# Expert weights laid out per partition, full-height rests, and the closing sums moved into the experts' block

### Which function is being tuned?

```python
# x: 2048 tokens x 512; E = 64 experts, top 8, capacity 256, hidden 192
topw, topi = jax.lax.top_k(softmax(x @ router_weight.T), 8)
topw = topw / jnp.sum(topw, axis=-1, keepdims=True)
xe = zeros((64, 256, 512)).at[flat_e, pos].set(x_rep, mode='drop')   # gather by expert
gu = jnp.einsum('ech,ehf->ecf', xe, gate_up_proj)                    # 512 -> 2 x 192
g, u = jnp.split(gu, 2, axis=-1)
h = jax.nn.silu(g) * u
ye = jnp.einsum('eci,eih->ech', h, down_proj)                        # 192 -> 512
y = sum over the 8 experts of a token of ye * topw
x = _layernorm(x + y)
```

### What was edited?

Four things. The host lays gate_up out per partition, with the columns in the order gate low, up low, gate high, up high, so that one partition's share of an expert (4 x 384 floats) is one contiguous run, and the kernel reads it without rearranging columns. The 64 remaining rows of down are loaded once instead of twice; their rounded values lie in partitions 0 to 63 of a tile `w2hl` and their rests in partitions 64 to 127 of the same tile, and two tiles of the hidden rows answer to it: `twice` (the rounded rows in both halves) and `twice_l` (their rests above, zeros below). `finish` is gone: its instructions stand at the end of the experts' block, in pieces of two tiles instead of four, and each sum's pieces are loaded when the last addition into that sum is in. The products of TensorE keep their number and shapes.

```diff
-        experts(nc, gate_up, down, x2_dram, table_dram, sum_dram, ident)
-        finish(nc, sum_dram, out)
+        experts(nc, gate_up, down, x2_dram, table_dram, sum_dram, ident, out)
...
+        PER = 2
+        PARTS = TILES // PER
+        LOADS = ((0, 0), (0, 1), (0, 2), (1, 0), (1, 1), (0, 3), (1, 2), (0, 4), (1, 3), (0, 5), (1, 4), (0, 6), (1, 5),
+                 (0, 7), (1, 6), (1, 7))
...
-        w2h = sb("w2h", [P, 2, 2, D], F32R)
-        w2l = sb("w2l", [P, 2, 2, D], F32R)
+        w2h = sb("w2h", [P, 2, D], F32R)
+        w2l = sb("w2l", [P, 2, D], F32R)
+        w2hl = sb("w2hl", [P, 2, D], F32R)
...
-        def halves(w, part):
-
-            return w.rearrange("p k (a f) -> p k a f", a=2)[:, :, :, part * P:P + part * H2]
-
-        def packed(w, part):
-
-            return w[:, :, part * 2 * P:2 * P + part * 2 * H2].rearrange("p k (a f) -> p k a f", a=2)
+        def part_cols(part):
+
+            return slice(0, 2 * P) if part == 0 else slice(2 * P, W1)
...
-                sp.dma_start(w1[:, e % RAW, :, :], gate_up[e].rearrange("(k p) f -> p k f", p=P))\
+                sp.dma_start(w1[:, e % RAW, :, :], gate_up[e].rearrange("p (k f) -> p k f", k=KD))\
                     .then_inc(w1_loaded[e % RAW], 16)
...
                 sp.dma_start(w2[:, e % RAW, 0, :], down[e, 0:P, :]).then_inc(w2_loaded[e % RAW], 16)
-                for part in range(2):
-                    sp.dma_start(w2[part * H2:(part + 1) * H2, e % RAW, 1, :], down[e, P:, :])\
-                        .then_inc(w2_loaded[e % RAW], 16)
+                sp.dma_start(w2[0:H2, e % RAW, 1, :], down[e, P:, :]).then_inc(w2_loaded[e % RAW], 16)
...
+            for i, g in LOADS:
+                until_added(sp, EXPERTS - SUMS + i)
+                sp.dma_start(rows[i][:, g * PER:(g + 1) * PER, :],
+                             sum_dram[i][g * PER * P:(g + 1) * PER * P, :].rearrange("(t p) d -> p t d", p=P))\
+                    .then_inc(rows_loaded[g], 16)
+            for t in range(TILES):
+                sp.wait_ge(final, t + 1)
+                sp.dma_start(out.rearrange("b (t p) d -> (b t) p d", p=P)[t], rows[0][:, t, :]).then_inc(out_stored, 16)
+            sp.wait_ge(out_stored, 16 * TILES)
...
-                    terms = ((hh, w2h, 0), (hh, w2l, 0), (hl, w2h, 0), (rest, w2h, 1), (rest, w2l, 1))
+                    terms = ((hh[:, s, cols], w2h[:, s, :]), (hh[:, s, cols], w2l[:, s, :]), (hl[:, s, cols], w2h[:, s, :]),
+                             (twice[:, s, cols], w2hl[:, s, :]), (twice_l[:, s, cols], w2hl[:, s, :]))
...
-                    act.activation(packed(w1h[:, e % 2, :, :], part), halves(w1[:, e % RAW, :, :], part), ACT.Copy)\
-                        .then_inc(w1h_ready, 1)
+                    cols = part_cols(part)
+                    act.activation(w1h[:, e % 2, :, cols], w1[:, e % RAW, :, cols], ACT.Copy).then_inc(w1h_ready, 1)
...
-                act.activation(w2h[:, e % 2, :, :], w2[:, e % RAW, :, :], ACT.Copy).then_inc(w2h_ready, 1)
+                act.activation(w2h[:, e % 2, :], w2[:, e % RAW, 0, :], ACT.Copy).then_inc(w2h_ready, 1)
+                act.activation(w2hl[0:H2, e % 2, :], w2[0:H2, e % RAW, 1, :], ACT.Copy).then_inc(w2h_ready, 1)
...
-                act.activation(hh[P - H2:, s, CAP:], hid[P - H2:, s, CAP:], ACT.Copy).then_inc(hh_ready, 1)
-                act.activation(rest[0:H2, s, :], hid[P - H2:, s, CAP:], ACT.Copy).then_inc(hh_ready, 1)
+                act.activation(twice[P - H2:, s, :], hid[P - H2:, s, CAP:], ACT.Copy).then_inc(hh_ready, 1)
+                act.activation(twice[0:H2, s, :], hid[P - H2:, s, CAP:], ACT.Copy).then_inc(hh_ready, 1)
...
-                dve.wait_ge(w2h_ready, e + 1)
-                dve.tensor_tensor(w2l[:, e % 2, :, :], w2[:, e % RAW, :, :], w2h[:, e % 2, :, :].bitcast(F32), ALU.subtract)\
+                dve.wait_ge(w2h_ready, 2 * e + 1)
+                dve.tensor_tensor(w2l[:, e % 2, :], w2[:, e % RAW, 0, :], w2h[:, e % 2, :].bitcast(F32), ALU.subtract)\
                     .then_inc(w2l_ready, 1)
+                dve.wait_ge(w2h_ready, 2 * e + 2)
+                dve.tensor_tensor(w2hl[P - H2:, e % 2, :], w2[0:H2, e % RAW, 1, :], w2hl[0:H2, e % 2, :].bitcast(F32),
+                                  ALU.subtract).then_inc(w2l_ready, 1)
...
-                dve.tensor_tensor(rest[P - H2:, s, :], hid[P - H2:, s, CAP:], hh[P - H2:, s, CAP:].bitcast(F32),
+                dve.tensor_tensor(twice_l[0:H2, s, :], hid[P - H2:, s, CAP:], twice[P - H2:, s, :].bitcast(F32),
                                   ALU.subtract).then_inc(hl_ready, 1)
...
+    gate, up = np.split(get("L0_ffn_gate_up_proj").reshape(EXPERTS, KD, P, 2 * HID), 2, 3)
+    gate_up = np.concatenate([gate[..., :P], up[..., :P], gate[..., P:], up[..., P:]], 3)
...
-        "gate_up": get("L0_ffn_gate_up_proj"),
+        "gate_up": gate_up.transpose(0, 2, 1, 3).reshape(EXPERTS, P, KD * 2 * HID),
```

More of the change, by code:

```diff
@@ L1370, in flat, with experts @@
     return t.rearrange("p a b -> p (a b)")
-def experts(nc, gate_up, down, x2_dram, table_dram, sum_dram, ident):
+def experts(nc, gate_up, down, x2_dram, table_dram, sum_dram, ident, out):
     with ExitStack() as mem:
@@ L1398, in experts @@
         w2 = sb("w2", [P, RAW, 2, D])
-        w2h = sb("w2h", [P, 2, 2, D], F32R)
-        w2l = sb("w2l", [P, 2, 2, D], F32R)
+        w2h = sb("w2h", [P, 2, D], F32R)
+        w2l = sb("w2l", [P, 2, D], F32R)
+        w2hl = sb("w2hl", [P, 2, D], F32R)
         sg = sb("sg", [P, 2, 2 * CAP])
         hid = sb("hid", [P, 2, 2 * CAP])
-        hh = sb("hh", [P, 2, 2 * CAP], F32R)
+        hh = sb("hh", [P, 2, CAP], F32R)
         hl = sb("hl", [P, 2, CAP], F32R)
-        rest = sb("rest", [P, 2, CAP], F32R)
+        twice = sb("twice", [P, 2, CAP], F32R)
+        twice_l = sb("twice_l", [P, 2, CAP], F32R)
         ye = sb("ye", [P, YE, CJ, D])
+        rows = [sb(f"rows{i}", [P, TILES, D]) for i in range(SUMS)]
+        stt = sb("stt", [P, TILES, 6])
+        mvc = sb("mvc", [P, TILES, 2])
+        root = sb("root", [P, TILES])
+        half = sb("last_half", [P, PER])
+        shift = sb("shift", [P, TILES])
         turn_ps = [ps(f"turn{j}") for j in range(CJ)]
@@ L1436, in experts @@
         added = [sem(f"added{i}") for i in range(SUMS)]
+        rows_loaded = [sem(f"rows_loaded{i}") for i in range(PARTS)]
+        row_sums = sem("row_sums")
+        half_set = sem("half_set")
+        spread_ready = sem("spread_ready")
+        var_ready = sem("var_ready")
+        var_shifted = sem("var_shifted")
+        root_ready = sem("root_ready")
+        shift_ready = sem("shift_ready")
+        final = sem("final")
+        out_stored = sem("out_stored")
         block = mem.enter_context(nc.Block())
@@ L1461, in load_first @@
                 wait(sp, w1l_ready, 2 * (e - RAW + 1))
-                sp.dma_start(w1[:, e % RAW, :, :], gate_up[e].rearrange("(k p) f -> p k f", p=P))\
+                sp.dma_start(w1[:, e % RAW, :, :], gate_up[e].rearrange("p (k f) -> p k f", k=KD))\
                     .then_inc(w1_loaded[e % RAW], 16)
             def load_second(e):
-                wait(sp, w2l_ready, e - RAW + 1)
+                wait(sp, w2l_ready, 2 * (e - RAW + 1))
                 sp.dma_start(w2[:, e % RAW, 0, :], down[e, 0:P, :]).then_inc(w2_loaded[e % RAW], 16)
-                for part in range(2):
-                    sp.dma_start(w2[part * H2:(part + 1) * H2, e % RAW, 1, :], down[e, P:, :])\
-                        .then_inc(w2_loaded[e % RAW], 16)
+                sp.dma_start(w2[0:H2, e % RAW, 1, :], down[e, P:, :]).then_inc(w2_loaded[e % RAW], 16)
             for c in STEPS:
@@ L1503, in _ @@
                 until_added(pool, e)
+            pool.wait_ge(half_set, 1)
+            for g in range(PARTS):
+                part = slice(g * PER, (g + 1) * PER)
+                pool.wait_ge(var_ready, PER * (g + 1))
+                pool.tensor_scalar(shift[:, part], mvc[:, part, 0], -1.0, None, ALU.mult)
+                pool.tensor_scalar(root[:, part], mvc[:, part, 1], 1.0, EPS, ALU.mult, ALU.add).then_inc(var_shifted, 1)
+                pool.wait_ge(var_shifted, g + 1)
+                pool.tensor_tensor(root[:, part], root[:, part], half[:, 0:PER], ALU.pow).then_inc(root_ready, 1)
+                pool.wait_ge(root_ready, g + 1)
+                pool.tensor_tensor(shift[:, part], shift[:, part], root[:, part], ALU.mult).then_inc(shift_ready, 1)
         @block.tensor
@@ L1532, in second_product @@
                 pe.wait_ge(hh_ready, 3 * (e + 1))
-                pe.wait_ge(w2l_ready, e + 1)
+                pe.wait_ge(w2l_ready, 2 * (e + 1))
                 for j in range(CJ):
@@ L1536, in second_product @@
                     cols = slice(j * P, (j + 1) * P)
-                    terms = ((hh, w2h, 0), (hh, w2l, 0), (hl, w2h, 0), (rest, w2h, 1), (rest, w2l, 1))
-                    for n, (h, w, part) in enumerate(terms):
```

(48 more changed lines are left out.)

### What did one profiled run look like?

How to read it: one execution, slowest core, us unless ns; L and a number is a source line. 1 busy time by engine, 2 the same in 40 slices (tenths; PEclk the granted TensorE clock), 3 DMA queues, 4 the chain that set the end, 5 groups by cost and what they waited for, 6 DMA issues and landing times. The chain is left out here.

```text
span 1468.2 us, 19354 instructions
## 1 busy us (share of the span) xinstructions
PE 1157.6 (79%) x6449; PEld 771.5 (53%) x6449; DVE 1073.0 (73%) x1463; ACT 844.9 (58%) x1456; POOL 1034.3 (70%) x804
## 2 busy tenths in 40 slices
PE   6489988889797897878864108999989999989950
PEld 2234434443244443444323107998888888889840
DVE  2479979799787897879863106887878787778746
ACT  5365566546664456563332006877777777677733
POOL 1678677877999879898983443876667676667642
PEclk9578988899886899779855557999999999999985
DMA  6518224532334232433201018999999999999968
GB/s 234 138 44 253 61 69 97 144 76 45 84 75 129 62 65 51 117 101 76 58 1 57 4 53 261 308 304 295 290 295 288 290 300 295 296 288 301 288 111 326
DMA packets 126898, 243.46 MB, mean 166 GB/s; under 512 B 21568, under 2 KB 54720, under 8 KB 126160
## 3 DMA queue, kind: packets, MB, share of 16 engines
q1 hardware_dynamic: 94032, 170.83, 40.2%
q0 software_dynamic: 32768, 71.39, 20.0%
HBM read 155.72 MB, written 52.89 MB: 142 GB/s over the span
## 5 line engine op out<-in xcount | busy, mean ns | idle before, releaser
L1144 DVE TENSOR_TENSOR_SCAN hst<-hst,dbu 128x512 f32<-128x512 f32 x256 | 299.3, 1215 | 116.6 <-POOL dbu L960 88.2
L960 POOL TENSOR_TENSOR dbu<-rep,bc 128x1024 f32<-128x1024 f32 x128 | 302.1, 2362 | 69.5 <-PE y_ps L355 35.8
L1492 POOL DMA_INDIRECT sum_rows<-ye,tokens x128 | 205.2, 1603 | 126.6 <-ACT ye L1561 97.3
L355 PE MATMUL y_ps<-dbu,cs 128*32 128x512 f32 x512 | 163.7, 724 | 82.7 <-DVE dbu L1150 71.9
L1484 POOL DMA_INDIRECT xe<-x_rows,tokens x128 | 161.2, 1259 | 61.2 <-issue 37.8
L732 ACT ACTIVATE hst<-rep,small_sb 128x512 f32<-128x512 f32 x256 | 165.9, 686 | 59.5 <-DVE dbu L1150 53.9
L393 PE MATMUL ring<-wqkv,xT 128*128 128x512 f32 x384 | 180.2, 614 | 0.3 <-DVE x2T L1232 0.2
L1629 DVE TENSOR_TENSOR w1l<-w,w1h 128x1024 fp32r<-128x1024 f32 (+1 forms) x128 | 117.1, 956 | 79.7 <-ACT w1h L1578 76.4
L1059 POOL DMA_INDIRECT slot_table<-tok_i,idx_s x128 | 128.5, 1004 | 60.0 <-issue 31.6
L1524 PE MATMUL low<-xh,w1h 128*128 128x256 f32 x512 | 152.0, 297 | 17.1 <-issue 16.0
L1150 DVE TENSOR_TENSOR dbu<-hst,bc 128x1024 f32<-128x1024 f32 x128 | 156.8, 1225 | 4.4
(11 more groups left out here) (174 smaller groups left out, 2650.3 us busy)
## 6 DMA issues: line engine op xcount, KB each, us to landing
w<-in_gate_up SPq DMA_DIRECT2D x64, 768.0 KB, 19.1
rep<-made SPq DMA_DIRECT2D x256, 128.0 KB, 2.4
w<-in_down SPq DMA_DIRECT2D x64, 256.0 KB
w<-in_down SPq DMA_DIRECT2D x128, 128.0 KB
bc<-bc_rows SPq DMA_DIRECT2D x64, 128.0 KB, 3.2
rows<-sum_rows SPq DMA_DIRECT2D x8, 1024.0 KB, 12.9
sum_rows<-x2T SPq DMA_DIRECT2D x1, 4608.0 KB, 16.8
xT<-in_x_turned SPq DMA_DIRECT2D x16, 256.0 KB, 3.0
```

Of the source, the lines that this page charges most:

```text
L355: ins = pe.matmul(y_ps[rows, :], sel, dbu[:, n % WORK, g, :], start=(k == 0), stop=(k == QUADS - 1))
L960: pool.tensor_tensor(dbu[:, n % WORK, :, :], rep[:, i % 2, :, 1, :], bc[:, k, 0, :].unsqueeze(1).broadcast_to([P, 2, T]), ALU.mult).then_i ...
L1144: dve.tensor_tensor_scan(h, h, dbu[:, n % WORK, i, :], 0.0, ALU.mult, ALU.add).then_inc(scanned, 1)
L1492: pool.indirect_dma_start(sum_dram[e % SUMS], bass.IndirectOffsetOnAxis(ap=tokens[:, e, j:j + 1], axis=0), ye[:, e % YE, j, :], None, comp ...
```

### What were the times without the change?

| what | value |
|---|---|
| median of 3 runs | 1467.44 us (1465.82 to 1467.47) |
| profiled execution | 1469.99 us, span 1468.2 us |
| busy share PE / VectorE / ScalarE / GpSimd | 79 / 73 / 58 / 70 % |
| experts, 1000 to 1300 us, of each 100 us: PE / VectorE / ScalarE / GpSimd busy | 91 to 94 / 78 to 81 / 75 to 78 / 68 to 69 us |
| the same: granted TensorE clock, DMA | 1.00, share 1.07 to 1.08, 293 to 296 GB/s |
| DMA share, 1420 to 1430 us | 0.34 |
| DMA share, 1440 to 1450 us | 1.05, 388 GB/s |
| end of the span | 1468.2 us |

### What was expected?

The prediction took the DMA, its two large queues filling the engines, to bound the experts. 0.95 us x 64 = 60 us there plus 12 us at the end gave 1395 us, range 1366 to 1430.

### What happened to the run time?

The edit saved 2.9% of the run time.

The changed kernel takes 1426.16 us (median of 4 runs, 1424.39 to 1427.06), the kernel before 1467.45 us in the same comparison: a ratio of 0.971 (95% interval 0.9682 to 0.9739), some 41 us less. The profiled executions have spans of 1424.5 and 1468.2 us, 43.7 us apart.

What follows compares the result with a forecast made beforehand.

Steps and rivals of the forecast that it cites:

- The main cause: Experts' weight loads: gate_up 43.5 to 33 us, down 22 to 16.5 us of queue time, 1.0 us per expert, 60 us taken.
- the price of a packet: Weights' queue: a 1536-byte packet costs about what 2048 bytes do, 85 to 86 ns; 6144 bytes three times 86, 258 ns.
- The first step that failed: the floor: Experts' step: the other engines need 6.88 us per expert, read where the weights are already in.
- The second: the step of the stretch: Experts: 8.33 us each between 1000 and 1300 us; the saving of 0.95 us was multiplied by 64 to 60 us.
- The third: the end: Closing sums and norm: 5 + 4 us gained before the first addition, about 3 us in the last norm, 12 us.
- A cost that was undersized: Down's rests in two halves: some 0.15 us more each on VectorE and ScalarE per expert, staying below the floor.
- The rival: Experts' DMA: gathered and added rows hold the queue, larger packets only delay them, nothing gained per expert; 1474 us, slower, chance 0.03.

### Why was the prediction right in its direction and too large?

The forecast was 1395 us (1366 to 1430), 72 us faster, of which 60 us were to come from the experts and 12 us from the end. It came to 1426 us, about 41 us faster and 4 us inside the slow end of the range: 35 us from the experts, 6 to 7 us from the end.

**The main cause was as forecast: the weights' transfers set the pace of the experts, and the change shortened them.** Engine time of the weights' queue fell from 71.7 to 55.7 us per expert, 16 us as forecast, and ScalarE's wait for gate_up, 47.6 us in 300, disappeared. With both load changes undone and everything else of the change kept, the experts' stage was 510.4 us long, against 510.1 before and 475.1 after, and the kernel took 1463 us. So taking back the two changes of the loads takes back all of the stage's 35 us; beside the old loads, forming down's rests in two instructions and reading the columns without rearranging gain nothing. No run has the new loads without these two.

That the 16 us came out is in part luck. Both levels had been put 6 us too low (65.5 and 49.5 us), as the sum counted 768 and 320 packets per expert where the queue moved 30352 / 36 = 843 and 14597 / 40 = 365; in the difference this cancels. The forecast gave 10.5 us to the longer runs and 5.5 us to the second copy of down's rest. Put back alone, the short runs cost 6.0 us of engine time and the second copy 5.9, both together 14.6, so the price of a packet, 85 ns for 1536 bytes and 258 ns for 6144, is not borne out by these runs one by one.

**The first step that failed: the floor.** The forecast took 6.88 us per expert as what the other engines need, from two VectorE instructions near the end. That was a VectorE step, at a place where TensorE had no further expert's rows to turn (to transpose for the products). With the turn, TensorE needs 2.88 + 1.44 + 2.30 + 0.87 = 7.49 us, back to back. The change left this work as it was, and the trace of the kernel before already shows it: the first products of successive experts start 7.48 or 7.49 us apart six times in a row from 942 to 987 us, the last time here (timeline):

```profile
979.53 0.36 PE L1524 MATMUL low<-xh,w1h 128*128 128x256 f32 x1
...
987.02 0.36 PE L1524 MATMUL low<-xh,w1h 128*128 128x256 f32 x1
```

The forecast step of 8.33 - 0.95 = 7.38 us lies below that; measured were 7.54 us on average, 0.16 x 63 = 10 us more. With 12 of TensorE's 54 products and turns left out, 1.44 us per step, the kernel took 1412.7 us and a step 7.32 us: TensorE did hold the step, and another limit lies 0.2 us beneath. VectorE's shortest steps are 7.17 us there, and GpSimd's gathers, scatters and the issue gaps before them fill 289 of 300 us; which of the two sets the 7.32 us no run separates.

**The second: the step of the stretch was taken for the step of the stage.** 8.33 us were measured from 1000 to 1300 us and multiplied by 64. But the first dozen experts ran at (987.90 - 899.12) / 12 = 7.4 us on average, before the wait for gate_up became frequent (0.9 us in all from 890 to 990 us, 47.6 from 1000 to 1300). The twelfth step ends here (timeline of the kernel before):

```profile
987.90 0.41 DVE L1651 TENSOR_TENSOR hl<-hid,hh 128x256 fp32r<-128x256 f32 x1
```

Over the stage the step before was 510.1 / 63 = 8.10 us; 0.23 x 63 = 14 us of the forecast gain were never lost. This and the floor together are the 25 us between 60 and 35.

**The third: the end.** Forecast were gains of 9 us up to the first closing addition and 3 us behind the last statistics. Measured: 18.2 us from the last scatter's issue to the first addition became 13.1, and 7.4 us from the last statistics to the end became 5.8, gains of 5.1 and 1.6 us, 6.7 together. With the old closing block put back the kernel took 1430.8 us, 4.6 us more than with the new one. The early loads of one sum were given no price, but run while the last scatter is under way: it landed in 7.75 us, and in 5.81 us when all closing loads were held until after it. Since holding them also delays the first addition by 1 us, the early loads are by these two traces still worth about that; the times do not tell the two kernels apart.

**A cost that was undersized and did not matter.** The rests of down in two halves were to cost VectorE 0.15 us per step. By busy time they did (684 + 685 ns instead of 1218 ns); on ScalarE it was 0.20 us (628 + 622 ns instead of 1046). The Trainium skill, "VectorE: DVE Perf Modes", in the section on the TRN2 errata, gives an fp32 tensor_tensor add as (N + 151) / 0.96 ns, measured there as 691 ns for 512 elements; for 1024 that is an estimate of 1224 ns. The trace agrees within 1%. By steps the halves cost twice that: from the start of these rests to VectorE's next instruction it is 1.13 us before (from 910.75 to 911.88) and 1.44 after (from 930.32 to 931.76), and VectorE's shortest common steps are 6.88 us before and 7.18 after. TensorE's 7.49 us hide it.

**Two parts of one gain.** With the short runs put back alone the stage was 5.8 us longer, with down's second copy alone 14.0, with both 35.3. They do not add up: 15.5 us, 0.25 us per step, are missing. That fits a step that TensorE holds at 7.49 us while the transfers would allow some 0.2 us less, as the run with fewer products suggests, but no run shows it by itself. Whoever undoes one of the two has left most of the gain in place.

The rival, that larger packets only delay the gathered and added rows so that nothing is gained, did not hold: the share of the gathering queue per expert stayed at 71 us (0.531 x 300 x 16 / 36 and 0.596 x 300 x 16 / 40). Its mechanism shows weakly, though, as the last section says.

### What carries over to other kernels?

When a transfer is shortened, the next limit has to be read from a full step of each engine's chain in the middle of the stage, with every instruction of the step in it, and not from the last steps, where the pipeline runs empty. A step time taken from a saturated stretch is not that of the whole stage: here the first twelve experts took 7.4 us each, the later ones 8.3 on average. Two savings on the same resource are judged by undoing each and both: where another engine lies close beneath, each alone looks small.

### What was not expected of the hardware?

The DMA share of the experts' stretch is 1.07 before and 1.06 to 1.07 after, and the same with 12 products fewer; it says that transfers overlap, not whether they set the step. The wait for gate_up tells more, 47.6 us before and none after, but it is no measure either: with both loads put back the stage was as long as before at 26.6 us of it, and with the second copy alone 14.0 us longer than the changed kernel's without any. What tells is undoing the loads.

Who waits differed between the two runs with one load change undone. With 128 KB more to load per expert in runs of 6144 bytes, gate_up is never waited for, but TensorE's weight loads wait 18.8 us for gathered rows in 300 us; with 128 KB less in runs of 1536 bytes it is 12.8 us for gate_up and 6.5 for gathered rows. The weights' queue takes the same engine time in both, 61.6 and 61.7 us per expert, yet the step is 7.76 and 7.63 us. The Trainium skill, "DMA: Bandwidth & Descriptors", in the section on queues, rings and completion order, says that an engine goes round its queues at packet granularity and drains a whole packet, typically 9 to 17 descriptors, before it switches. That longer runs thereby give the weights' queue more of an engine per turn is a guess: the waits fit it, but these two runs differ in bytes as well, and no run here isolates it.
